# Edges of 0 and -1 in a two-layer graph attention kernel, and half of the clip bounds on ScalarE

## What was changed

The edge tile holds -1 where there is an edge and 0 elsewhere, instead of 1 and 0. The clip bound is made from it with the factor -160; for every odd step ScalarE makes it, in place of VectorE. The mask of layer 1 is a logical and, in place of a minimum, and n is g plus edge. The second weighting multiplies the edge by the same tiles of w_hi and w_lo that g uses, and the negated copies y are gone, with GpSimd's two operations per piece and their place in SBUF; TensorE waits for w itself.

```diff
+def bound_by_scalar(s):
+    return s % 2 == 1
...
-            def make_y(r):
...
-                nc.gpsimd.tensor_scalar(y_hi[:, at, :], w_hi[:, place_h, tiles, DV:DX], -1.0, 0.0,
-                                        ALU.mult, ALU.add).then_inc(s_yp, 1)
-                pool.wait_ge(s_wlo, r + 1)
-                nc.gpsimd.tensor_scalar(y_lo[:, at, :], w_lo[:, place_h, tiles, DV:DX], -1.0, 0.0,
-                                        ALU.mult, ALU.add).then_inc(s_yp, 1)
...
-                make_y(r)
...
                 if jt % PT == 0:
-                    pe.wait_ge(s_yp, 2 * r + 2)
+                    pe.wait_ge(s_wh, r + 1)
+                    pe.wait_ge(s_wlo, r + 1)
...
-                    for w, y in ((w_hi, y_hi), (w_lo, y_lo)):
-                        if both:
-                            last = nc.tensor.matmul(o[:, DV:DX], edge[:, jt, (t0 + t) * P:(t0 + t + 1) * P],
-                                                    y[:, y_at(q, jt), :], start=False, stop=False,
-                                                    skip_group_check=True)
-                        else:
-                            last = nc.tensor.matmul(o[:, DV:DX], n_bufs[:, made % 4, tok], w[:, h, jt, DV:DX],
-                                                    start=False, stop=False, skip_group_check=True)
+                    rest = edge[:, jt, (t0 + t) * P:(t0 + t + 1) * P] if both else n_bufs[:, made % 4, tok]
+                    for w in (w_hi, w_lo):
+                        last = nc.tensor.matmul(o[:, DV:DX], rest, w[:, h, jt, DV:DX],
+                                                start=False, stop=False, skip_group_check=True)
...
+            def make_clip(s):
+
+                g, c = divmod(s, NC)
+                act.wait_ge(s_edge, s + 1)
+                act.wait_ge(s_cl, H * (s - 1))
+                nc.scalar.activation(clip_hi[:, s % 2, :, :], edge[:, 2 * c:2 * c + 2, g * GROUP:(g + 1) * GROUP],
+                                     ACT.Identity, scale=-2 * CLIP, bias=consts[:, 2:3]).then_inc(s_ch_a, 1)
...
                 if k in ENDED_AT:
                     side(ENDED_AT[k])
+                if k % H == 2 and k // H + 1 < STEPS and bound_by_scalar(k // H + 1):
+                    make_clip(k // H + 1)
...
                 nc.vector.tensor_scalar(edge[:, 2 * c:2 * c + 2, g * GROUP:(g + 1) * GROUP], adj_in[:, s % 2, :, :],
-                                        0.0, None, ALU.not_equal).then_inc(s_edge, 1)
+                                        0.0, 1.0, ALU.is_equal, ALU.subtract).then_inc(s_edge, 1)
...
-                                        2 * CLIP, -CLIP, ALU.mult, ALU.add).then_inc(s_ch, 1)
+                                        -2 * CLIP, -CLIP, ALU.mult, ALU.add).then_inc(s_ch, 1)
...
                 if h == 0:
-                    dve.wait_ge(s_ch, g * NC + c + 1)
+                    by_scalar, by_vector = bounds(g * NC + c)
+                    if bound_by_scalar(g * NC + c):
+                        dve.wait_ge(s_ch_a, by_scalar)
+                    else:
+                        dve.wait_ge(s_ch, by_vector)
...
                 nc.vector.tensor_tensor(g_bufs[:, m % 4, 0:n * P], step_bufs[:, m % 4, 0:n * P], there,
-                                        ALU.min).then_inc(s_g, 1)
+                                        ALU.logical_and).then_inc(s_g, 1)
...
                     nc.vector.tensor_tensor(n_bufs[:, made % 4, 0:n * P], g_bufs[:, m % 4, 0:n * P], there,
-                                            ALU.subtract).then_inc(s_n, 1)
+                                            ALU.add).then_inc(s_n, 1)
...
-                if k % H == 2 and s < STEPS:
+                if k % H == 2 and s < STEPS and not bound_by_scalar(s):
                     make_clip(s)
```

More of the change, by code:

```diff
@@ L53 @@
 PT = NT // 2
-WIDE = PT // 2
-WIDE_ALL = PIECES // 2
-Y_TILES = WIDE_ALL * WIDE + (PIECES - WIDE_ALL) * PT
 DMA = 16
@@ L72, in low_by_vector, with bounds @@
     return k % LOW_EVERY == LOW_EVERY - 1 or k == UNITS - 1
+def bound_by_scalar(s):
+    return s % 2 == 1
+def bounds(s):
+    by_scalar = sum(bound_by_scalar(i) for i in range(s + 1))
+    return by_scalar, s + 1 - by_scalar
 def lows(k):
@@ L98, in narrow_before @@
     return sum(not wide(p, jt) for p, jt in SEQ[:m])
-def y_at(q, jt):
-    return q * WIDE + jt % PT // 2 if q < WIDE_ALL else WIDE_ALL * WIDE + (q - WIDE_ALL) * PT + jt % PT
 def side_jobs():
@@ L225, in build @@
                  "parts": 1024, "ctx": 2048}
-        sizes1 = {"w_hi": H * NT * DX // 2, "w_lo": H * NT * DX // 2, "y_hi": Y_TILES * DV // 2,
-                  "y_lo": Y_TILES * DV // 2, "steps": 2 * HALF, "g": 2 * HALF, "n": 2 * HALF,
+        sizes1 = {"w_hi": H * NT * DX // 2, "w_lo": H * NT * DX // 2, "steps": 2 * HALF, "g": 2 * HALF, "n": 2 * HALF,
                   "ctx1": NT * F, "prod_b": PT * DX}
@@ L256, in build @@
         w_lo = place["w_lo"].bitcast(F16).rearrange("p (h t d) -> p h t d", h=H, t=NT)
-        y_hi = place["y_hi"].bitcast(BF16).rearrange("p (t d) -> p t d", d=DV)
-        y_lo = place["y_lo"].bitcast(F16).rearrange("p (t d) -> p t d", d=DV)
         step_bufs = place["steps"].bitcast(BF16).rearrange("p (u n) -> p u n", u=4)
@@ L287, in build @@
         s_edge = sem("edge_made")
-        s_ch = sem("clip_hi_made")
+        s_ch = sem("clip_hi_made_by_vector")
+        s_ch_a = sem("clip_hi_made_by_scalar")
         s_s0 = sem("scores_filled")
@@ L335, in build @@
         s_wlo = sem("w_low_made")
-        s_yp = sem("y_made")
         s_st = sem("steps_made")
@@ L834, in sums1 @@
                 h = W_PIECES[r][2]
-                q, made = 2 * h + jt // PT, narrow_before(m)
+                made = narrow_before(m)
                 both = wide(p, jt)
                 if jt % PT == 0:
-                    pe.wait_ge(s_yp, 2 * r + 2)
+                    pe.wait_ge(s_wh, r + 1)
+                    pe.wait_ge(s_wlo, r + 1)
                 pe.wait_ge(s_g, m + 1)
```

## The computation

```python
# x: (8, 2048, 256) float32; adj: (2048, 2048) int32, about 1.6% ones; H = 4 heads of D = 64
# layer 0: masked softmax attention per chunk of 256 neighbours, the 8 chunks summed
scores = jnp.clip(einsum(q, k) / 8, -10, 10)          # by chunk j
scores = jnp.where(mask == 0, -10.0, scores)
attn = softmax(scores, axis=-1)                       # within a chunk
out = (einsum(attn, v) summed over chunks) @ Wo.T + bo + x
x = layernorm(x + layernorm(out) * gamma + beta)
# layer 1: graph attention
Wh = x @ W
e = leaky_relu(s_src[i] + s_dst[j], 0.2)              # rank one before the kink
alpha = softmax(where(adj != 0, e, -inf), axis=j)
x = layernorm(x + elu(einsum(alpha, Wh)))
```

## Where the time went without the edit

| | before |
|---|---|
| median of 3 runs | 610.85 us (610.47 to 611.7) |
| the profiled execution's own time | 617.75 us |
| its span on the slowest core | 616.0 us (cores 600.7 to 616.0) |
| TensorE busy | 515.4 us (84%) |
| VectorE busy | 511.6 us (83%) |
| ScalarE busy | 450.1 us (73%) |
| GpSimd busy | 346.9 us (56%) |

### One profiled run, no edit

The page is one execution under the profiler, slowest core; times in us unless marked ns, Lnnn a source line. Parts: engine busy times, 40 slices in busy tenths (PEclk is TensorE's granted clock), DMA queues, the critical chain, the costliest instruction groups (busy, mean ns, idle before and its releaser), DMA issues.

```text
span 616.0 us, 21533 instructions; the slowest of 8 cores (600.7 to 616.0 us)
## 1 busy us (share of the span) xinstructions
PE 515.4 (84%) x9166; PEld 425.8 (69%) x9166; DVE 511.6 (83%) x904; ACT 450.1 (73%) x907; POOL 346.9 (56%) x246
## 2 busy tenths in 40 slices
PE   4799798799778898988998886889777779997992
PEld 3577576567555666665786565788777679997992
DVE  1488789888989999899899983846999999996874
ACT  1387676688788987869977884457976678895694
POOL 0266455676988978889788985622755550000102
PEclk9899999999999999999999988879998998997997
DMA  7543725231223231232321005010130361310013
GB/s 187 136 89 99 161 78 137 60 116 36 70 71 104 75 99 37 72 98 78 104 64 42 3 1 103 3 36 2 31 43 3 37 156 19 38 23 17 4 38 102
DMA packets 32191, 41.13 MB, mean 67 GB/s; under 512 B 2592, under 2 KB 20704, under 8 KB 32096
## 3 DMA queue, kind: packets, MB, share of 16 engines
q1 hardware_dynamic: 31120, 38.97, 26.2%
q10 hardware_dynamic: 976, 0.79, 0.5%
HBM read 29.23 MB, written 4.23 MB: 54 GB/s over the span
## 4 chain that ended last, share of the span: by engine, by line
PE 33%; DVE 25%; ACT 17%; issue 13%; DMA 6%; SPq 3%; POOL 2%; DVEq 0%; ACTq 0%; POOLq 0%
PE ps L851 10%; DVE room L1293 8%; ACT room L936 6%; PE ps L804 6%; DVE room L1348 5%; PE ps L785 5%; PE ps L856 4%; ACT ps L970 4%; DMA room<-room 4%; ACT room L1022 2%; PE ps L686 2%; PE ps L728 2%; PE ps L860 2%; DVE room L1318 2%; DMA adj_in<-a_scratch 2%
## 5 line engine op out<-in xcount | busy, mean ns | idle before, releaser
L532 POOL TENSOR_TENSOR room<-room 128x1024 f16<-128x1024 f32 x112 | 219.5, 1969 | 96.5 <-ACT room L936 91.1
L936 ACT ACTIVATE room<-room,consts 128x1024 f32<-128x1024 f32 x128 | 148.2, 1157 | 66.8 <-DVE room L1293 65.9
L851 PE MATMUL ps<-room 128*128 128x130 bf16 (+3 forms) x2048 | 173.4, 216 | 27.5 <-DVE room L1348 14.5
L804 PEld LDWEIGHTS ps<-room 128*128 128x128 bf16 (+1 forms) x4096 | 139.3, 99 | 62.7 <-issue 43.6
L804 PE MATMUL ps<-room 128*128 128x65 bf16 (+1 forms) x4096 | 146.5, 195 | 32.3 <-DVE room L1318 26.9
L1022 ACT ACTIVATE room<-adj_in,b_step 128x1024 bf16<-128x1024 f32 (+1 forms) x144 | 142.0, 1043 | 40.3 <-DVE room L1348 34.1
L1293 DVE SCALAR_TENSOR_TENSOR room<-ps,clip_hi 128x1024 f32<-128x1024 f32 x128 | 154.8, 1210 | 11.3 <-PE ps L785 10.4
L851 PEld LDWEIGHTS ps<-room 128*128 128x128 bf16 x2048 | 132.4, 100 | 32.6 <-DVE room L1348 16.8
L785 PE MATMUL ps<-room 128*128 128x512 f16 x512 | 133.2, 383 | 10.4 <-DMA room<-room 10.4
L856 PE MATMUL ps<-room,edge 128*128 128x65 bf16 x1376 | 129.2, 197 | 3.1 <-issue 3.1
L1348 DVE TENSOR_TENSOR room<-room,edge 128x1024 bf16<-128x1024 bf16 (+1 forms) x144 | 106.6, 774 | 19.2 <-ACT room L1022 11.0
(11 more groups left out here) (125 smaller groups left out, 521.8 us busy)
## 6 DMA issues: line engine op xcount, KB each, us to landing
adj_in<-adjT SPq DMA_DIRECT2D x32, 512.0 KB, 3.9
room<-room SPq DMA_DIRECT2D x32, 128.0 KB, 2.4
adj_in<-a_scratch SPq DMA_DIRECT2D x8, 512.0 KB, 8.6
room<-room SPq DMA_DIRECT2D x32, 64.0 KB, 2.1
xk<-x SPq DMA_DIRECT2D x4, 512.0 KB, 4.2
x_scratch<-xk SPq DMA_DIRECT2D x4, 512.0 KB, 3.5
xt_wh<-x_scratch SPq DMA_DIRECT2D x1, 2048.0 KB, 10.9
xt_wh<-xT SPq DMA_DIRECT2D x3, 512.0 KB, 6.2
```

The source lines that it names most:

```text
L532: nc.gpsimd.tensor_tensor(probs_lo[:, k % LOWS, :, :], probs[:, k % PROBS, :, :], probs_hi[:, k % PROBS, :, :], ALU.subtract).then_inc(s_l ...
L804: last = nc.tensor.matmul(ps[:, 4 + k % 2, t * DV:t * DV + width], p[:, slot, j, t * P:t * P + P], v[:, c, h, j, :], start=(j == 0 and t = ...
L851: last = nc.tensor.matmul(o[:, 0:DX if both else DV], g_bufs[:, m % 4, tok], w[:, h, jt, 0:DX if both else DV], start=first, stop=False, s ...
L936: nc.scalar.activation(probs[:, k % PROBS, :, :], probs[:, k % PROBS, :, :], ACT.Exp, scale=0.125, bias=consts[:, 0:1]).then_inc(s_e0, 1)
```

## Measured

New time over old: 0.990, so faster.

| | before | after |
|---|---|---|
| median of 20 runs each | 614.29 us | 607.99 us |
| ratio, after to before | | 0.990 (0.9869 to 0.993) |
| span of the profiled execution, slowest core | 616.0 us | 603.2 us |
| VectorE busy | 511.6 us | 494.5 us |
| ScalarE busy | 450.1 us | 465.6 us |

The kernel is 1.0% faster, about 6 us. (These runs of before are 20, the 610.85 us told earlier was the median of three; ratios leave out runs in which the cores of one die ran at a lower clock.)

The account below looks back on a forecast made before the run. The prediction took VectorE to set the pace in layer 0, with little room on the other engines, and VectorE to be nearly full early in layer 1. Gains of 3 + 4 = 7 us gave 604 us, range 597 to 613.

Parts of the forecast that it names:

- Layer 0: VectorE sets the pace: Layer 0, 100 to 370 us: about 13 clip bounds of 831 ns leave VectorE, at most 11 us, 3 us counted.
- Layer 1: the masks lose about 19 us beside GpSimd: Layer 1, 440 to 520 us: 49 masks run faster without the negated copies, 5.5 us less, 4 us counted.
- my proportion: Layer 1: copies' share of the masks' 19 us loss taken as 11 of 38 us GpSimd work, 5.5 us.
- The rival with the logical and at one element a cycle: Layer 1 masks: logical and takes 1081 ns per 1,024 elements, 51 us less what is hidden, about 645 us; slower overall 0.20.
- ScalarE's passes all on the path: Layer 0, lesser rival: 13 × 1.1 us of ScalarE bounds lengthen the path, less VectorE's gain, about 615 us; slower overall 0.20.

## Looking back

### Why the prediction was right, and where its sum was not

The main cause: two parts of the 6 us are shown. Moving half of the clip bounds from VectorE to ScalarE shortens layer 0, by 2.2 us in its steady part and by 4.5 us at most. Taking the negated copies from GpSimd shortens layer 1 by about 2.0 us, mostly since GpSimd's products, which stood behind the copies in its queue, no longer fall on a VectorE instruction at the end of a pass, the sums of one head over up to 8 tiles of tokens. That is 4.2 us; the rest lies in stretches that scatter from core to core by more than it. Layer 0 is 128 units, each with one clip on VectorE; its steady part is from the clip of unit 40 to the last. With the bounds moved alone, that part took 224.7 us, as in the changed kernel, against 226.9 before, and layer 1 hardly moved. With the edges of 0 and -1 alone, without the copies, it took 227.0 us, and the first 80 of VectorE's 144 masks in layer 1 took 142.9 us against 145.4 before and 143.4 with the whole change; with the copies made again but read by nobody, 144.9.

*The time.* I forecast 604 us from 610.85, a ratio of 0.989; measured was 0.990 (0.9869 to 0.993). The median of 20 runs, 607.99 us, lies 4 us above the forecast, and that of the kernel before, 614.29, about as far above the 610.85 that I started from. That the sum came so near is partly luck: layer 1's 4 us are twice what the first 80 masks gained, and about 2 us of the gain are in no stretch that the runs could tell apart.

*Layer 0: VectorE sets the pace, of up to 11 us I count 3, as ScalarE's passes stand in front of its exponentials and scalings.* The mechanism held in the main, the size was near. The clips came 4.5 us sooner over the whole layer (336.3 us from first to last, 340.8 before); 2.2 of that is in the steady part, the other 2.3 in the first 40 units, where cores scatter by 7 to 8 us, so that this part is uncertain. In the steady part VectorE's busy time fell by 8.5 us (211.5 to 203.0, medians of 8 cores), and its waits rose by 6.3, which is why 8.5 bought 2.2. With ScalarE's later passes left out, as well as VectorE's, the stretch took 221.9 us: ScalarE's passes gave back 2.8 us. Of these 1.2 to 1.8 us are a wait that I didn't name: in five or six of eleven steps VectorE's first clip begins 0.09 us after ScalarE's bound, 0.17 to 0.66 us after its scores. The other 3.5 us would have been lost even if ScalarE's bounds cost nothing: VectorE's clip then waits for scores from TensorE, 9.1 us against 1.8 before in 140 to 360 us of one core.

*Layer 1: the masks lose about 19 us beside GpSimd, the copies' share of it is 11/38, 5.5 us, I count 4.* This step failed in its reason. The masks and n took 99.1 us over the first 80 masks before and 98.6 after, 0.5 us less and not 5.5. The loss is not shared out by GpSimd's busy time. A mask that meets GpSimd's work waits until the one instruction that runs there has ended: all 198 masks and n that were held before (over 800 ns instead of about 690), and all 150 after, ended 0.53 to 0.56 us after an instruction of GpSimd's. Where the copies held a mask, a product often holds it now. What fell was the rest of VectorE's work there, by 2.7 us. Of this 1.7 us are a maximum over 8 columns at the end of each pass, which took up to 1066 ns when a product of GpSimd's ran beside it and now takes 173 at most, as the products come some 2 us sooner with no copies ahead of them. The stretch of the first 80 masks became 2.0 us shorter. With the copies made again, read by nobody and waited for by nobody, 0.5 us of that was left: it was the copies' time on GpSimd, not TensorE's wait. The Trainium skill, SBUF — State Buffer, section Who interferes with whom, says that VectorE and GpSimd contend only for a shared pair of ports, and that this is an exclusive lock. The traces agree with that and not with my proportion: a pair of masks took 1.28 us or 3.48 to 4.08.

*The rival with the logical and at one element a cycle, 645 us.* It didn't happen: 686 ns against 685 ns for the minimum.

*ScalarE's passes all on the path, 615 us.* Of 12.8 us of passes in the steady part, 2.8 reached it.

What stays open: how much of the first 40 units' difference is the change's. With the bounds moved alone they took 110.2 us, with the edges alone 112.3, with the copies made for no one 111.7 and with ScalarE's passes left out 111.4, against 113.8 before. Transfers differ by as much: in the first 138 us of core 0 the scores waited 9.5 us for them before, and 6.0 with the bounds moved alone. Open, too, is why the last clip and the first mask lie 15.3 to 20.7 us apart, by core and run, and 15.5 to 16.8 with the whole change.

### What to carry to other kernels

Where four engines are each 85% to 94% busy in one loop, moving an operation from the busiest to another buys a fraction: here 8.5 us less work on VectorE gave 2.2, and the engine that took it over gave back 2.8 of the 5.0 that dropping the operation altogether would have given. Work on GpSimd costs VectorE time even where no one waits for it, so copies that a sign choice makes needless are worth removing; but price it by which VectorE instructions sit beside which GpSimd instructions, and by what then moves up in GpSimd's queue, not by GpSimd's busy share. When whole runs scatter by more than the parts are worth, compare the starts of one instruction over steady stretches on all cores.

### What the runs showed of the hardware that was not expected

A VectorE maximum over 8 columns, 170 ns by itself, took up to 1066 ns beside a product of GpSimd's, and ended 0.03 us after it. A step of 390 columns with one of its two inputs in PSUM was not held: before, on all cores, it took 550 to 553 ns beside GpSimd's work and 556 to 559 without. The copies suffered as well: a tile of 520 columns took 0.63 us ahead of the masks, on core 3 before, and 1.06 beside them. And VectorE and GpSimd took turns, instruction by instruction: in a block of three to five GpSimd instructions each mask waited for one of them alone, so that a pair of masks took 3.48 us beside a low half of the products and a copy.
